# A four-layer decoder on eight cores: new first transfers and order in the latent stage, the last cross-attention scored by key with a bf16 bias, constants moved to GpSimd

## The chip, the cores and the metric

The kernel runs on the eight cores of one Trainium2 chip. Each core works on one batch element (128 tokens of 128 features), with all weights of its own, and the cores exchange nothing. The metric is the device time in microseconds of the slowest core. An engine here is TensorE (PE; its weight loads are listed as PEld), VectorE (DVE), ScalarE (ACT), GpSimd (POOL) or SyncE (SP).

## The reference, cut to what matters

Four decoder layers; each adds an attention, a cross-attention to a context of 128 tokens, and a feed-forward part to x, each behind a layer norm without weights:

```python
x = x + _L0_attn_ref(_layernorm(x), ...)       # latent attention, rope, causal
x = x + _L0_xattn_ref(_layernorm(x), ctx, ctx, ...)
x = x + _L0_ffn_ref(_layernorm(x), ...)        # 16 relu hinges for each of 64 features
x = x + _L1_attn_ref(_layernorm(x), ...)       # phase memory: running sums by position and by key
x = x + _L1_xattn_ref(...); x = x + _L1_ffn_ref(...)
x = x + _L2_attn_ref(...)                      # recurrence, 128 steps
x = x + _L2_xattn_ref(...); x = x + _L2_ffn_ref(...)
x = x + _L3_attn_ref(...)                      # 16 heads, sparse mask
x = x + _L3_xattn_ref(_layernorm(x), ctx, ctx, ...)
x = x + _L3_ffn_ref(...)                       # ternary weights, 8-bit activations
```

The parts that the change touches, shortened:

```python
# _L0_ffn_ref
h = relu(s[..., None] * W1 + b1); g = einsum('btmh,mh->btm', h, W2) + b2; out = g @ Wout + bout
# _L1_attn_ref, its end
blended = bw[..., 0:1] * pos_ret + bw[..., 1:2] * kv_ret       # then a layer norm and Wo
# _L3_xattn_ref
attn = einsum('bhqd,bhkd->bhqk', Q, K) * scale + bias          # bias[h] = -slope[h] * |i - j|
out = softmax(attn) @ V; return out @ Wo + bo
```

## The kernel before

One program is written per stage, with one list of instructions for each engine; `programs` holds them in the order of the layers, and each engine runs its lists one after the other. Nothing is scheduled by a planner: the order on each engine is the order of the code, and engines meet at semaphores that count named steps (`P.step`, `V.after`). The stages are L0a, L0x, L0f, L1a, L1x, L1f, L2a, L2x, L2f, L3a, L3x, L3f. Each begins when the last matmul of the stage ahead ("out") is in PSUM: VectorE takes statistics (line 200), ScalarE the inverse root (217, 219), VectorE normalises (206), TensorE transposes (242), VectorE copies the result (211). TensorE runs matmuls on zeros (`fill`, line 230, or 236 in the recurrence) while it would wait; their number at each place stands in the table `FILLS`.

Weights come in packs, each one transfer, issued by SP and ACT at the start: x, C (identity and two masks), ctx, R, L0, V0, rows, X0, L1, X1, L2 on SP, Q and U on ACT, later L3 and M2 (lines 669, 670 and 1771 to 1782).

Attention in most stages goes "by key": four matmuls give scores by query, one round of four heads each (line 397; 775 in L0a), from which VectorE takes the lowest of each row (491); POOL and, for the last round, VectorE split it into two bf16 parts (472, 474). Sixteen small matmuls give the scores again, turned (406), eight matmuls per round subtract the lowest (417), ScalarE takes the exponent of a round in one instruction (460), and TensorE sums (424) and weighs the values (432). Nothing has to be transposed then. L3x alone goes "by query": its bias ("alibi", f32, 512 columns a round) is added by f32 matmuls with the identity (265, 268); ScalarE takes 16 exponents with their sums (341), TensorE transposes the 16 tiles (293, 299), VectorE copies them (350, 366).

L0a, the latent stage: projections q and k (733, 735), two joined maps, the transposed context (747), four "rope" groups of four matmuls with maps of pack R (718), values (757), the query map (762), causal masks added by matmul, as [key, query] and turned (387, 391), and then attention by key. L0f adds residual and two biases by three matmuls (248, 250) ahead of the eight hinge matmuls (1069). L1a ends with line 1127 (position part times its weight), 1129 to 1134 and a layer norm.

## Time and profile before

| | |
|---|---|
| runs | 210.18, 210.21, 211.03 us; median 210.21 |
| profiled execution | 210.12 us, span of its slowest core (2) 208.3 us |
| spans of the eight cores | 205.6 to 208.3 us |
| busy on core 2 | PE 193.3 us (93%), DVE 99.3, ACT 83.3, POOL 29.4 |
| chain that ended last | PE 80%, DVE 10%, ACT 3%, issue 3% of the span |
| stages on core 2 | L0a to 23.2, L0x to 34.8, L0f to 40.8, L1a to 53.5, L1x to 64.4, L3a to 182.5, L3x to 196.4 |

TensorE's 93% is no bound by itself: 54.0 and 36.2 us of it are matmuls on zeros. What counts is the chain from stage to stage, so each stage has to be read by itself: what ended last ahead of each of its steps.

### The profile page before, as it was taken

How to read it: one execution, taken by the hardware profiler on the slowest of the kernel's cores; microseconds unless marked ns; L12 is line 12 of the kernel's file. 1: busy time of each engine (PE TensorE's matmuls, PEld its weight loads, DVE VectorE, ACT ScalarE, POOL GpSimd, SP SyncE). 2: the span in 40 equal slices, each digit the busy share in tenths (PEclk: the TensorE clock that was granted, in tenths of full speed). 3: DMA queues.
4: the chain of work that ended last, by engine and by line, in shares of the span. 5: the costliest groups of instructions: out<-in, count | busy, mean ns of one | idle time of the engine just before them, and what ended most of it. 6: DMA issues, size and time to landing. Idle time of an engine off the chain costs nothing.

```text
span 208.3 us, 5757 instructions; the slowest of 8 cores (205.6 to 208.3 us)
## 1 busy us (share of the span) xinstructions
PE 193.3 (93%) x2492; PEld 101.6 (49%) x2492; DVE 99.3 (48%) x282; ACT 83.3 (40%) x295; POOL 29.4 (14%) x72
## 2 busy tenths in 40 slices
PE   7999999999897899999999999999999998998973
PEld 2748666865483343333334333333574373854431
DVE  2167363647555733500704997000714955336654
ACT  3224525885145362333332333333555451519230
POOL 5002239069220001000001000000300000100000
PEclk9999999999999999999999999999999999999999
DMA  6992000499300000000000000000000000000000
GB/s 117 269 311 92 3 0 3 156 327 269 164 3 0 0 3 0 3 3 3 0 3 5 5 0 3 3 3 0 3 3 0 0 0 3 0 3 0 0 0 14
DMA packets 2191, 9.24 MB, mean 44 GB/s; under 512 B 243, under 2 KB 1267, under 8 KB 1779
## 3 DMA queue, kind: packets, MB, share of 16 engines
q1 hardware_dynamic: 1878, 8.55, 13.5%
q8 instruction: 19, 0.31, 0.7%
q10 hardware_dynamic: 288, 0.33, 0.6%
q14 instruction: 6, 0.05, 0.1%
HBM read 8.82 MB, written 0.07 MB: 43 GB/s over the span
## 4 chain that ended last, share of the span: by engine, by line
PE 80%; DVE 10%; ACT 3%; issue 3%; DMA 1%; POOL 1%; DVEq 0%; POOLq 0%
PE psum L236 16%; PE psum L1463 15%; PE psum L230 7%; PE psum L417 5%; PE psum L1700 3%; PE psum L424 2%; PE psum L397 2%; PE psum L406 2%; DMA residual<-in_x 1%; PE psum L265 1%; PE psum L1710 1%; PE psum L432 1%; PE psum L242 1%; DVE normed L206 1%; PE psum L1682 1%
## 5 line engine op out<-in xcount | busy, mean ns | idle before, releaser
L236 PE MATMUL psum<-zeros 128*32 128x320 bf16 x250 | 54.0, 297 | 0.0
L1442 ACT ACTIVATE scratch<-psum 128x1 f32<-128x1 f32 x128 | 21.9, 171 | 48.2 <-PE psum L1463 47.6
L1463 PEld LDWEIGHTS psum<-scratch,weights_L 128*32 128x32 f32 x1016 | 20.0, 108 | 43.2 <-ACT scratch L1442 42.5
L230 PE MATMUL psum<-zeros 128*128 128x512 bf16 x133 | 36.2, 399 | 1.0 <-DVE zeros L641 1.0
L1463 PE MATMUL psum<-scratch,weights_L 128*32 128x1 f32 x1016 | 30.8, 181 | 2.0
L230 PEld LDWEIGHTS psum<-zeros 128*128 128x128 bf16 x133 | 13.1, 104 | 15.0 <-issue 4.1
L460 ACT ACTIVATE probs<-psum 128x512 f32<-128x512 f32 x20 | 11.1, 598 | 19.0 <-PE psum L417 19.0
L186 ACT ACT_TABLE_LOAD x12 | 15.4, 1283 | 1.8 <-PEq L1985 1.6
L236 PEld LDWEIGHTS psum<-zeros 128*32 128x32 bf16 x250 | 15.5, 96 | 0.0
L491 DVE TENSOR_REDUCE lowest<-psum 128x4 f32<-128x512 f32 x20 | 12.5, 684 | 6.1 <-PE psum L397 4.1
L417 PE MATMUL psum<-minus,lowest 128*128 128x128 bf16 x160 | 11.1, 220 | 0.2 <-POOL lowest L474 0.2
L593 POOL TENSOR_TENSOR key_blocks_L<-keysT_L,weights_C 128x512 f32<-128x512 f32 x4 | 4.2, 1038 | 49.3 <-DVE keysT_L L580 29.6
L417 PEld LDWEIGHTS psum<-minus,lowest 128*128 128x128 bf16 x160 | 9.0, 98 | 2.1 <-POOL lowest L474 0.5
L217 ACT ACTIVATE log_var<-moments,ln_eps 128x1 f32<-128x1 f32 x11 | 3.2, 294 | 15.9 <-DVE moments L202 15.4
L472 POOL CAST lowest<-lowest 128x4 bf16<-128x4 f32 x15 | 2.8, 188 | 40.6 <-DVE lowest L491 39.4
L1700 PE MATMUL psum<-weights_M,normedT_padded 128*128 128x512 f32 x16 | 7.4, 604 | 0.0
L341 ACT ACTIVATE probs<-psum,lowest 128x128 f32<-128x128 f32 x16 | 5.6, 377 | 3.4 <-DVE lowest L355 3.4
L933 DVE COPY raw_qT<-psum 128x120 f32<-128x120 f32 x1 | 0.3, 282 | 13.3 <-PE psum L910 13.3
L424 PE MATMUL psum<-probs,sum_blocks 128*32 128x128 f32 x160 | 6.3, 276 | 0.0
L469 POOL TENSOR_SCALAR lowest<-lowest,rstd_wide 128x4 f32<-128x4 f32 x3 | 0.9, 298 | 35.4 <-DVE lowest L491 35.4
L206 DVE TENSOR_SCALAR normed<-psum,moments,rstd 128x128 f32<-128x128 f32 x9 | 3.7, 410 | 4.5 <-ACT rstd L219 4.5
L200 DVE BATCH_NORM_STATS2 stats<-psum 128x6 f32<-128x128 f32 x9 | 2.7, 300 | 6.1 <-PE psum L896 2.3
(412 smaller groups left out, 290.0 us busy)
## 6 DMA issues: line engine op xcount, KB each, us to landing
weights_L<-in_L SPq DMA_DIRECT2D x1, 2369.0 KB, 11.4
weights_M<-in_M SPq DMA_DIRECT2D x1, 2248.0 KB, 18.6
weights_X<-in_X SPq DMA_DIRECT2D x1, 1153.0 KB, 12.8
weights_L<-in_L SPq DMA_DIRECT2D x1, 613.0 KB, 9.7
weights_X<-in_X SPq DMA_DIRECT2D x1, 527.0 KB, 8.0
weights_L<-in_L SPq DMA_DIRECT2D x1, 448.0 KB, 13.1
weights_R<-in_R SPq DMA_DIRECT2D x1, 256.0 KB, 5.8
weights_V<-in_V SPq DMA_DIRECT2D x1, 224.0 KB, 6.4
```

The source lines that it names most:

```text
L186: act.preload_act_table_set(name)
L206: vec.tensor_scalar(normed[:], source, moments[:, 0:1], rstd[:], ALU.subtract, ALU.mult).then_inc(vec_done, V.step(f"{s}.xn"))
L230: pe.matmul(target, zeros16[:], over_slots(zeros16[:])[:, 0:target.shape[-1] // T], start=True, stop=True)
L236: pe.matmul(psum[32 * j:32 * j + 32, n, 0:5 * 64], zeros16[:, 0:32], zeros16[:, 0:64].unsqueeze(1).broadcast_to([128, 5, 64]), start=True, ...
L341: last = act.activation(probs[:, g, j], score_bank(g, j), ACT.Exp, bias=lowest[:, h:h + 1], scale=-1.0, accum_out=sums[:, h:h + 1])
L417: last = pe.matmul(scores_of(g)[:, j], lowest16[:, part, h:h + 1].broadcast_to([128, T]), minus16[:], start=False, stop=part == 1, skip_gr ...
L424: last = pe.matmul(psum[LAT * j:LAT * j + LAT, 2, 0:128], sum_blocks[:, LAT * g:LAT * g + LAT], probs[:, g, j], start=g == 0, stop=g == RO ...
L460: act.activation(probs[:, g].rearrange("p j k -> p (j k)"), bank(TURNED[g]), ACT.Exp, scale=-1.0).then_inc(act_done, A.step(f"{s}.exp{g}"))
L491: vec.tensor_reduce(lowest[:, SLOTS * g:SLOTS * g + SLOTS], slots(bank(g)), AXIS_X, ALU.min).then_inc(vec_done, V.step(f"{s}.lowest{g}"))
L1442: act.activation(states[:, t:t + 1], bank(2)[:, t:t + 1], ACT.Tanh).then_inc(state_made, 1)
L1463: last = pe.matmul(psum[32 * j:32 * j + 32, 2, t:t + 1], W("L2", "wh", 32 * j, 32), states[:, t - 1:t], start=False, stop=True, skip_group ...
L1700: pe.matmul(hidden_bank(e), normedT, W("M2", "experts", e * 2 * EH, 2 * EH), start=False, stop=True).then_inc(pe_done, P.step(f"{s}.hidden ...
```

## The change

- The identity comes in the transfer of x (128 KB instead of 64). Packs Q and U become one, with a narrower l2o (32 columns instead of 128); R holds only the maps of one head (64 + 64 columns) and the two masks, 67 KB, and is issued by ACT; POOL multiplies these maps by the slot mask into the four rope maps. SP then issues L0, V0, ctx, rows and the rest.
- In L0a the k matmul goes ahead of q, a bias product is taken in two steps, the context is transposed just ahead of the scores; the values and three fills (two before) go between the q ropes and the k ropes. Of the four turned causal masks two come behind the scores and two inside the shifts. There are 8 fills at the start instead of 9.
- In L0f the two bias matmuls go: b2 times wout is one matmul in L0x, copied by ScalarE; POOL adds bout to it and, later, both to the residual. TensorE waits for POOL there.
- In L1a the product of line 1127 goes to ScalarE, and VectorE takes the key products first.
- L3x goes by key: the bias is three bf16 parts. Two parts are added to the scores by query, all three to those by key, for round 0 ahead of the scores and for rounds 1 to 3 inside the shifts. Its output bias is added by POOL. Pack L3 grows from 4738 to 5890 columns.

```diff
@@ COLUMNS and FILLS @@
-    "C": [("identity", 128), ("slot", SLOTS), ("less", 2)],
-    "U": [("lat_k", 128), ("l2o", ROUNDS * LAT), ("wv", D), ("v_b", 1)],
-    "R": [("q_first", 128), ("q_second", 128), ("k_lat", 128), ("k_swap", 128)],
+          ("lat_k", 128), ("l2o", LAT), ("wv", D), ("v_b", 1)],
+    "R": [("q_maps", 2 * LAT), ("k_maps", 2 * LAT), ("slot", SLOTS), ("less", 2)],
-          [("alibi", H * T), ("gate", FF), ("up", FF), ("down", FF)],
+          [("xo_b", D), ("alibi", ALIBI_PARTS * H * T // 2), ("gate", FF), ("up", FF), ("down", FF)],
...
@@ by key, new @@
+        def alibi_parts(pe, n, g, parts, first=True):
+            tile = W("L3", "alibi").bitcast(BF16)
+            for part in range(parts):
+                at = (part * ROUNDS + g) * FF
+                pe.matmul(bank(n), ident16[:], tile[:, at:at + FF], start=first and part == 0, stop=False,
+                          skip_group_check=True)
...
             def shift(g):
+                if g in late_alibi:
+                    alibi_parts(pe, turned[g], g, ALIBI_PARTS, False)
+                if late_mask is not None and g not in masked:
+                    pe.matmul(bank(TURNED[g]), late_mask[:], over_slots(ident16[:]), start=False, stop=False,
+                              skip_group_check=True)
...
@@ latent stage, POOL and TensorE @@
+                pool.wait_ge(loaded["R"], 16)
+                pool.tensor_tensor(
+                    head_maps[:, 0:256].rearrange("p (j m l) -> p j m l", j=SLOTS, m=2),
...
+                    pool_done, G.step(f"{s}.q_maps"))
...
-                pe.wait_ge(loaded["R"], 16)
+                pe.wait_ge(pool_done, G.after(f"{s}.q_maps"))
                 pe.wait_ge(act_done, A.after(f"{s}.q"))
...
-                by_key_turned_masks(pe, causal16, range(ROUNDS))
+                pe.wait_ge(loaded["ctx"], 16)
+                pe.transpose(context_bank, context[:], ident).then_inc(pe_done, P.step("contextT"))
...
+                by_key_turned_masks(pe, causal16, (0, 1))
+                pe.wait_ge(act_done, A.after("contextT"))
...
-                by_key_tensor(pe, s, latent(q_map), latent(k_lat), values["self"], True, n)
+                by_key_tensor(pe, s, latent(q_map), latent(k_lat), values["self"], (0, 1), n, causal16)
...
@@ hinge feed-forward @@
+                pool.tensor_tensor(residual, residual, hinge_bias, ALU.add).then_inc(pool_done, G.step(f"{s}.residual"))
...
-                start_sum(pe, s, n, "hinge", [(W("X0", "b2", part=slice(0, M)).broadcast_to([M, T]),
-                                               W("X0", "wout", part=slice(0, M)))])
+                start_sum(pe, s, n, bias_added=True)
...
@@ phase memory @@
-                vec.wait_ge(vec_done, V.after(f"{s}.w_pos"))
-                ts(ret_cos, ret_cos, w_pos, None, ALU.mult).then_inc(vec_done, V.step(f"{s}.pos"))
...
+                act.wait_ge(vec_done, V.after(f"{s}.w_pos"))
+                act.activation(ret_cos, ret_cos, ACT.Copy, scale=w_pos).then_inc(act_done, A.step(f"{s}.pos"))
...
@@ last cross-attention, TensorE @@
+                    for g in range(ROUNDS):
+                        alibi_parts(pe, g, g, 2)
...
-                    bias(2)
+                    alibi_parts(pe, turned[0], 0, ALIBI_PARTS)
...
@@ L0x @@
+            pe.matmul(bank(5, 128), W("X0", "b2", part=slice(0, M)).broadcast_to([M, T]),
+                      W("X0", "wout", part=slice(0, M)), start=True, stop=True).then_inc(
+                pe_done, P.step("L0x.hinge_bias"))
```

TensorE in the latent stage, before, from the rope groups (weights_R) to the scores (the 16 matmuls on scratch) and the turned scores behind them; `causal,ident` and `ident,causal` are the two forms of the mask:

```order
L747 MATMUL psum<-weights_C,context 128x128
L718 MATMUL psum<-scratch,weights_R 128x128 x16
L230 MATMUL psum<-zeros 128x256 x2
L757 MATMUL psum<-scratch,normedT_padded 128x128
L762 MATMUL psum<-scratch,weights_V 64x512 x2
L387 MATMUL psum<-causal,ident 128x512 x3
L391 MATMUL psum<-ident,causal 128x512 x4
L387 MATMUL psum<-causal,ident 128x512
L775 MATMUL psum<-scratch 128x128 x16
L406 MATMUL psum<-scratch 128x128 x16
L443 MATMUL psum<-residual,weights_C 128x128
L417 MATMUL psum<-minus,lowest 128x128 x32
```

The same place after the change; L624 are the rope groups, L662 the values, L679 the context, L686 the scores:

```order
L624 MATMUL psum<-scratch 128x128 x8
L662 MATMUL psum<-scratch,normedT_padded 128x128
L232 MATMUL psum<-zeros 128x256 x3
L624 MATMUL psum<-scratch 128x128 x8
L672 MATMUL psum<-scratch,weights_V 64x512 x2
L259 MATMUL psum<-causal,ident 128x512 x3
L679 MATMUL psum<-residual_and_identity,context 128x128
L259 MATMUL psum<-causal,ident 128x512
L686 MATMUL psum<-scratch 128x128 x16
L263 MATMUL psum<-ident,causal 128x512 x2
L285 MATMUL psum<-scratch 128x128 x16
L327 MATMUL psum<-residual_and_identity 128x128
```

The values moved between the rope groups, the context behind three masks, and the turned masks behind the scores.

TensorE at the end of L0a and the start of L0x after the change, from the context's keys and values to the transpose (L244); before, the row L1645 is not there, and the others stand in the same order:

```order
L447 MATMUL psum<-contextT,weights_X 128x128
L451 MATMUL psum<-weights_X,contextT 128x128
L452 MATMUL psum<-rows,ones 128x128
L1645 MATMUL psum<-weights_X 128x128
L232 MATMUL psum<-zeros 128x512 x7
L244 MATMUL psum<-residual_and_identity,normed 128x128
```

One matmul has come in ahead of the seven fills, and the fills are still seven.

TensorE in L3x before, from its query matmul to the output matmul's neighbourhood; L265 is the f32 bias, L277 and L280 the scores, L293 and L299 the transposes:

```order
L862 MATMUL psum<-normedT_padded,weights_L 128x128
L265 MATMUL psum<-weights_L,weights_C 128x512
L277 MATMUL psum<-key_blocks_L,qT 128x256 x2
L280 MATMUL psum<-key_blocks_L,qT 128x512
L265 MATMUL psum<-weights_L,weights_C 128x512
L280 MATMUL psum<-key_blocks_L,qT 128x512 x2
L293 MATMUL psum<-weights_C,probs 128x128 x8
L307 MATMUL psum<-probsT,values_L 32x128 x4
L230 MATMUL psum<-zeros 128x512 x2
L293 MATMUL psum<-weights_C,probs 128x128 x4
L307 MATMUL psum<-probsT,values_L 32x128 x4
L299 MATMUL psum<-weights_C,probs 128x128 x2
```

After it; L270 is the bf16 bias, L276 the scores, L285 the turned scores, L301 the shifts:

```order
L765 MATMUL psum<-normedT_padded,weights_L 128x128
L270 MATMUL psum<-weights_L,ident 128x512 x3
L276 MATMUL psum<-key_blocks_L,qT 128x512 x4
L285 MATMUL psum<-qT,key_blocks_L 128x128 x16
L301 MATMUL psum<-minus,lowest 128x128 x8
L270 MATMUL psum<-weights_L,ident 128x512 x3
L301 MATMUL psum<-minus,lowest 128x128 x8
L270 MATMUL psum<-weights_L,ident 128x512 x3
L301 MATMUL psum<-minus,lowest 128x128 x8
L270 MATMUL psum<-weights_L,ident 128x512 x3
L301 MATMUL psum<-minus,lowest 128x128 x8
L308 MATMUL psum<-probs,sum_blocks 32x128 x4
```

The transposes are gone, and nine bias matmuls stand between the four groups of shifts.

## Rows read from the trace of the kernel before

**Rows 1.** Spans of two of the eight cores:

```profile
core 0: 205.6 us, clock 0.995
core 2: 208.3 us, clock 0.999
```

**Rows 2.** Timeline of core 0, TensorE, its first scores (start us, busy us, engine, line):

```profile
12.80 1.17 PE L775 MATMUL psum<-scratch 32*128 32x128 f32 x32
```

**Rows 3.** Timeline of core 2, TensorE in the latent stage, and its first two VectorE steps:

```profile
0.97 4.02 PE L230 MATMUL psum<-zeros 128*128 128x512 bf16 x9 [0.97 <-DVE zeros L641]
8.09 0.59 PE L741 MATMUL psum<-weights_Q,weights_U 128*128 128x1 f32 x2
8.82 0.48 PE L747 MATMUL psum<-weights_C,context 128*128 128x128 f32 x1
12.21 1.63 PE L762 MATMUL psum<-scratch,weights_V 128*64 128x512 f32 x4
13.78 0.82 PE L387 MATMUL psum<-causal,ident 128*128 128x512 bf16 x3
14.43 1.03 PE L391 MATMUL psum<-ident,causal 128*128 128x512 bf16 x4
15.61 1.17 PE L775 MATMUL psum<-scratch 32*128 32x128 f32 x32
18.08 2.29 PE L417 MATMUL psum<-minus,lowest 128*128 128x128 bf16 x32
...
3.86 0.29 DVE L200 BATCH_NORM_STATS2 stats<-residual 128x6 f32<-128x128 f32 x1 [2.64 <-DMA residual<-in_x]
14.13 0.69 DVE L663 TENSOR_TENSOR scratch<-scratch 128x512 f32<-128x512 f32 x1
```

**Rows 4.** Busy time by stretch, core 2; the last number is the DMA rate in GB/s:

```profile
2.00:4.00 2.00, 2.00 (x7) 0.67 (x5) 0.14 (x1) 0.91 (x1) 1.62 (x4) 1.00 1.17 237
```

**Rows 5.** Timeline of core 2, start of L0x:

```profile
24.01 1.69 PE L230 MATMUL psum<-zeros 128*128 128x512 bf16 x7
24.37 0.41 DVE L206 TENSOR_SCALAR normed<-psum,moments,rstd 128x128 f32<-128x128 f32 x1 [0.60 <-ACT rstd L219]
```

**Rows 6.** Timeline of core 2, L0f and the norm of L1a:

```profile
37.95 0.48 PE L250 MATMUL psum<-rows,ones 1*128 1x128 f32 x2
38.78 2.05 PE L1069 MATMUL psum<-scratch 128*128 128x128 f32 x16
39.84 1.28 ACT L186 ACT_TABLE_LOAD   x1
41.42 0.29 ACT L217 ACTIVATE log_var<-moments,ln_eps 128x1 f32<-128x1 f32 x1 [0.29 <-DVE weight_scales L537]
```

**Rows 7.** Timeline of core 2, end of L1a:

```profile
48.54 0.69 POOL L547 TENSOR_SCALAR scratch<-weights_X,weight_inverses 128x512 f32<-128x512 f32 x1
48.59 0.39 PE L1242 MATMUL psum<-scratch,weights_L 128*128 128x128 f32 x2
48.63 0.68 DVE L1127 TENSOR_SCALAR scratch<-scratch,small 128x128 f32<-128x128 f32 x1
49.42 0.29 DVE L1131 TENSOR_TENSOR scratch<-psum,scratch 128x128 f32<-128x128 f32 x1
```

**Rows 8.** Timeline of core 2, attention by key without a mask, L1x:

```profile
53.52 0.30 DVE L200 BATCH_NORM_STATS2 stats<-psum 128x6 f32<-128x128 f32 x1 [0.58 <-PE psum L1251]
59.21 2.28 PE L417 MATMUL psum<-minus,lowest 128*128 128x128 bf16 x32
63.85 0.49 PE L896 MATMUL psum<-weights_X,resultT 128*128 128x128 f32 x2 [0.16 <-DVE resultT L506]
```

**Rows 9.** Timeline of core 2, TensorE's shifts in L3a, then L3x from its statistics to its output matmul:

```profile
177.56 2.01 PE L417 MATMUL psum<-minus,lowest 128*128 128x128 bf16 x32
182.46 0.30 DVE L200 BATCH_NORM_STATS2 stats<-psum 128x6 f32<-128x128 f32 x1 [0.58 <-PE psum L896]
195.83 0.49 PE L896 MATMUL psum<-weights_L,resultT 128*128 128x128 f32 x2
```

More of the change, by code:

```diff
@@ L242, in ln_tensor, with start_sum @@
             pe.transpose(turn_bank, normed[:], ident).then_inc(pe_done, P.step(f"{s}.turn"))
-        def start_sum(pe, s, n, bias_row=None, more=()):
-            if s != "L0a":
+        def start_sum(pe, s, n, bias_row=None, more=(), bias_added=False):
+            if bias_added:
+                pe.wait_ge(pool_done, G.after(f"{s}.residual"))
+            elif s != "L0a":
                 pe.wait_ge(act_done, A.after(f"{s}.residual"))
-            pe.matmul(out_bank(n), ident, residual[:], start=True, stop=False)
+            pe.matmul(out_bank(n), ident, residual, start=True, stop=False)
@@ L270, in softmax_tensor_scores @@
-        def softmax_tensor_scores(pe, s, keys, key_ready, filled, between=lambda g: None):
-            for g in range(ROUNDS):
-                if g == 0:
-                    key_ready(pe)
-                part = slice(LAT * g, LAT * g + LAT)
-                if g == 0:
-                    for half in range(2):
-                        pe.matmul(pair_bank(half), qT[part], keys[part, PAIRS[half]], start=not filled,
-                                  stop=True).then_inc(pe_done, P.step(f"{s}.scores0" + "ab"[half]))
-                else:
-                    pe.matmul(bank(g), qT[part], keys[part].rearrange("p j k -> p (j k)"), start=not filled,
-                              stop=True).then_inc(pe_done, P.step(f"{s}.scores{g}"))
-                between(g)
-                if g < ROUNDS - 1:
-                    fill(pe, bank(4), FILLS[f"score{g}"])
@@ L331, in softmax_scalar @@
-        def softmax_scalar(act, s, before=lambda g: None):
-            for g in range(ROUNDS):
-                before(g)
-                if g:
-                    act.wait_ge(vec_done, V.after(f"{s}.lowest{g}"))
-                for j in range(SLOTS):
-                    h = SLOTS * g + j
-                    if g == 0 and j % 2 == 0:
-                        act.wait_ge(vec_done, V.after(f"{s}.lowest0" + "ab"[j // 2]))
-                    last = act.activation(probs[:, g, j], score_bank(g, j), ACT.Exp, bias=lowest[:, h:h + 1],
-                                          scale=-1.0, accum_out=sums[:, h:h + 1])
-                    if g == ROUNDS - 1 and j == 1:
-                        last.then_inc(act_done, A.step(f"{s}.exp{g}a"))
-                last.then_inc(act_done, A.step(f"{s}.exp{g}"))
@@ L731, in tensor @@
-                pe.wait_ge(loaded["Q"], 16)
+                for g in range(ROUNDS):
+                    part = slice(LAT * g, LAT * g + LAT)
+                    last = pe.matmul(bias_bank[part], W("Q", "l2o"), W("Q", "k_lat_b"), start=True, stop=True,
+                                     skip_group_check=True)
+                last.then_inc(pe_done, P.step(f"{s}.bias_first"))
+                fill(pe, bank(7), FILLS["turned"])
                 pe.wait_ge(vec_done, V.after(f"{s}.xnT"))
+                pe.matmul(k_bank, W("Q", "wk"), normedT, start=True, stop=True).then_inc(pe_done, P.step(f"{s}.k"))
@@ L800, in attention @@
             extra = extra or {}
+            turned = ALIBI_TURNED if alibi else TURNED
             def vector(vec):
@@ L894, in tensor @@
-                fill(pe, bank(3 if alibi is None else 0), FILLS["result"])
+                pe.wait_ge(act_done, A.after(f"{s}.residual"))
+                if mask is not None:
+                    by_key_turned_masks(pe, mask, (2,))
+                pe.wait_ge(vec_done, V.after(f"{s}.q"))
+                if mask is not None:
+                    by_key_turned_masks(pe, mask, (1,))
+                key_ready(pe)
+                by_query_tensor(pe, s, keys, alibi or mask is not None)
+                if mask is not None:
+                    by_key_turned_masks(pe, mask, (0, 3))
@@ new lines, in tensor @@
+                by_key_tensor(pe, s, lambda g, j: qT[LAT * g:LAT * g + LAT],
+                              lambda g, j: keys[LAT * g:LAT * g + LAT, j], table, range(ROUNDS) if mask is not None else (0,) if alibi else (),
+                              n if o_b and not alibi else None, turned=turned,
+                              late_alibi=(1, 2, 3) if alibi else ())
+                if alibi or not o_b:
+                    start_sum(pe, s, n, bias_row, bias_added=bool(o_b))
+                fill(pe, bank(3), FILLS["result"])
@@ L1403, in vector @@
             def vector(vec):
-                ln_vector(vec, s, residual[:], lambda e: e.wait_ge(vec_done, V.after(f"{before}.out")))
+                ln_vector(vec, s, residual, lambda e: e.wait_ge(vec_done, V.after(f"{before}.out")))
                 take_turned(vec, s)
```

325 lines of the change are left out of this document (119 added, 206 removed).

## The prediction, made before the changed kernel had run

> **What bounds the kernel now.** I read the spans of the cores first. They differ by 2.7 us (205.6 on core 0, 208.3 on core 2 [rows 1]), though all cores do the same work. The timelines of the two show where this arises: the first scores start at 12.80 on core 0 and at 15.61 on core 2 [rows 2, 3], a difference of 2.81, as large as that of the spans. After the first scores the cores run alike; the time is that of the core which leaves the start of the latent stage last. On core 2 the nine starting fills take 4.02 us, 0.43 each for 512 columns, which is TensorE at 1.2 GHz; the same width as a mask takes about 0.22 from 13.78 on, which is 2.4 GHz [rows 3]. In between TensorE was busy, but with small f32 products. So core 2 went through most of L0a at the lower clock.
>
> Then I read each touched stage by its timeline: what was ready, and what was waited for. In L0a the turned keys are ready at 14.13 + 0.69 = 14.82, but the scores start at 15.61, behind eight mask matmuls: TensorE's queue is late by 0.79 [rows 3]. At the start of L0x the normalised tile is ready at 24.37 + 0.41 = 24.78, and the seven fills run to 25.70 [rows 5]: TensorE is late again. In L0f the hinge matmuls start behind two bias matmuls, and 0.30 later than the end of the table load ScalarE takes the next log (39.84 + 1.28 = 41.12 against 41.42 [rows 6]). In L1a VectorE is the chain: its position product holds it while the key sums lie ready [rows 7]. L3x takes 195.83 - 182.46 = 13.37 us from its statistics to its output matmul, where an attention by key without bias (L1x) takes 63.85 - 53.52 = 10.33 [rows 8, 9].
>
> **The change part by part.** All terms are on the profiled execution: 210.12 us, of which the span is 208.3 and 1.8 lies outside it. Its time is 0.09 below the median of the runs, so I carry no correction.
>
> *L0a, the transfer of x.* It doubles to 128 KB. At 237 GB/s, what moved from 2 to 4 us [rows 4], 64 KB more is 0.27 us; if the larger pack Q, issued at the same time, takes turns with it, twice that. Bounds +0.27 and +0.54; I take +0.35. R is only 67 KB now and lands behind Q; POOL's two multiplies of 256 columns come after it. The nearest row is 0.69 for 512 columns [rows 7], so about 0.7 us for both, and the q ropes need them only after k, q and the joined maps. I cost POOL at nothing; the cover is the k and q matmuls and their copies. If R lands late, each us late is a us on the path.
>
> The same rows show another price for that multiply. VectorE's product of 128 columns (line 1127) started while POOL's instruction ran (48.54 to 49.23), took 0.68 and ended just behind it [rows 7]. The Trainium skill (SBUF — State Buffer, "SBUF: two separate sides") says that VectorE and GpSimd share one pair of ports that is locked for a whole instruction and that the other fully waits; the row agrees. By that rule the first normalisation of L0a, which reads and writes SBUF, would wait for a map multiply that is running: up to about 0.35 more, and a sum that much higher. I do not know whether they meet, and leave it in the range.
>
> *L0a, the front.* The context transpose (0.48) and the two-pass bias product (0.59) stand between the joined maps and the ropes [rows 3]. The transpose leaves; the bias product goes ahead into the wait for the transposed norm, but now pushes the k matmul there. Bounds nothing and -1.07; I take -0.6. One fill of 256 columns more between the rope groups costs half of 0.43, +0.2. The values only change places with the k ropes. Together -0.4.
>
> *L0a, the masks.* Four turned masks stood before the scores: from 14.43 to 15.30, where the next mask starts by its matmul row [rows 3] (four times 0.22), 0.87. The context transpose (about 0.35 at the higher clock) takes their place. The scores cannot gain more than the 0.79 that they were late, so -0.5 (0 to -0.79). The four masks are not gone: two stand between the scores and the turned scores, two inside the shifts. TensorE's queue there was full from 15.61 to 18.08 + 2.29 = 20.37 but for short waits on the lowest values, so of 0.87 between 0.43 and 0.87 comes back; I take +0.55. L0a in all: +0.35 - 0.4 - 0.5 + 0.55 = 0. The start gains little, since what is taken from ahead of the scores is paid behind them.
>
> *L0x.* One f32 matmul with a short contraction is added ahead of seven unchanged fills. Two such in L0f take 38.78 - 37.95 = 0.83 [rows 6], so 0.41 each. The fills already end 0.92 behind the tile that they wait for [rows 5], so all of it is on the path: +0.41. Nothing later in the stage has slack to give it back; its chain (copy, query, scores) is serial.
>
> *L0f.* The two bias matmuls go (0.83), but TensorE waits for POOL to add to the residual. One addition of 128 columns is at most the 0.69 of the 512-column instruction [rows 7]; it starts with the residual copy, beside the two input matmuls. So the hinges start between 0.83 earlier and a little later. ScalarE's table load ends only 0.30 before the log it now serves, whatever the hinges do [rows 6]. So -0.30, with 0.1 on the other side.
>
> *L1a.* VectorE's key products start at 49.42; the key sums are done at 48.59 + 0.39 = 48.98 [rows 7]. With the position product gone to ScalarE, which is idle then, they start at about 49.03: -0.39. One small product now stands behind them instead of ahead: +0.05. So -0.34 (-0.45 to 0). ScalarE's product of 128 columns begins behind the root and has some 0.8 us until the blend.
>
> *L3x.* By key without bias is 10.33. Added are nine bf16 matmuls of 512 columns inside the shifts, 0.215 each as the masks [rows 3]: 1.93. The shifts in L1x took 2.28 with their waits for POOL and VectorE, in L3a, where the queue was full, 2.01 [rows 8, 9]; these waits (0.27) vanish under the added matmuls: 1.66. Three more stand between query and scores, 0.64, against two fills (0.43) there before in L1x: +0.2, of which half hides behind the query copy. Sum 10.33 + 1.66 + 0.1 = 12.09 against 13.37: -1.28. The eight early bias matmuls (1.7 us) take the place of f32 ones that cover the norm already; the cover is statistics, root and normalisation, and should they outlast it, each 0.1 is on the path. Bounds: the three exponents of the tail could come to be waited for (+0.6), or half of the bias could hide (-0.8). The residual's bias by POOL lies beside ten us of other work.
>
> *Larger pack L3, rows, memsets.* The pack lands long before the recurrence is over, some 80 us; nothing.
>
> **Sum:** 0 + 0.41 - 0.30 - 0.34 - 1.28 = -1.51, and 210.12 - 1.51 = 208.6 us.
>
> **The rivals.**
>
> *The clock comes later.* With 8 fills of 0.43 the first burst ends at 4.39 instead of 4.99, and x lands later, so TensorE idles about 1 us before its first transpose, where core 2 idled 0.47 [rows 3]. Core 2 had such a gap and then ran at 1.2 GHz until 13.78. For it: less work ahead of the scores, and a longer gap. Against it: that core already shows a late rise, and the slowest core alone counts. The price: the stretch from the scores to the end of the shifts, 4.76 us at 2.4 GHz [rows 3], would double where TensorE bounds it; with three quarters at the lower clock +3.6, so 212.2. It decides from 2.7 us of that stretch at 1.2 GHz (then the time passes 211.26). The Trainium skill (TensorE: Matmul & The Clock Gate, "What's actually happening") says that the halved clock is the default and that activity lifts it; the starting fills at 0.43 agree.
>
> *L3x gives nothing.* The stage by key with twelve bias matmuls becomes as long as by query: the shifts wait for the bias, the exponents for the shifts. For it: TensorE was full in this stretch in L3a. Against it: 13.37 is 3.04 above L1x, and 1.9 is all that the matmuls can add. Time 208.6 + 1.28 = 209.9, no change.
>
> *The start gains more.* No core stays at the lower clock as long as core 2, or the front keeps all of its bounds: -1.07 + 0.2 - 0.79 + 0.43 + 0.27 = -0.96 for L0a: 207.6; if the worst core is also quicker by half of the 2.7 that cores differ, 206.9.
>
> *The change adds its waits only:* R or the maps late by 1 us, with no gain in the front: 210.0, inside the middle.
>
> **How the numbers follow.** The forecast has a chance of 0.58, with a range of its own from 207.7 to 209.4; about a tenth of it lies within 0.5% of before. The clock rival has 0.12, no gain in L3x or late maps 0.18 together, the larger gain 0.12. A difference of 0.5% is 1.05 us, about what a measurement of this kernel tells from no change: faster means below 209.16, slower above 211.26. Faster: 0.52 + 0.12 = 0.64. Same: 0.06 + 0.18 = 0.24. Slower: 0.12. The range reaches from 207.2, half into the larger gain, to 210.0, which takes in the middle case and leaves out the clock rival.
>
> **What would show it right or wrong.** On the slowest core, the time from the first statistics to the scores: about 11.2 (from 11.75); the stretch from scores to the last shift longer by 0.5. In L0x the fills end some 1.3 us behind the normalised tile. In L0f the log starts right at the end of the table load. Line 1127's successor on VectorE is gone and the key products start 0.4 after the last key sum's matmul began. L3x takes about 12.1 from statistics to output matmul, without a gap before its shifts. The prediction is wrong if the shifts or scores of L0a run at 0.43 per 512 columns on the slowest core, if L3x takes over 13, or if the q ropes wait for POOL.

## The result, and the profile after

The changed kernel takes 211.86 us (median of 10 runs, 211.21 to 212.19); the kernel before, beside it, 210.30 (10 runs, 208.59 to 211.87). The ratio is 1.0077, with a 95% interval from 1.0056 to 1.0097: slower by 0.8%, where 208.6 was forecast. Ratios, spreads over executions and the times in brackets, here and below, leave out executions in which a die was disturbed. Each ratio is against the kernel before as it ran beside that kernel (medians 209.3 to 210.3), so it is not the quotient by 210.30.

The spans of the profiled execution (211.94 us), three of the eight cores, against 205.6 and 208.3 [rows 1]:

```profile
core 0: 208.1 us, clock 0.989
core 2: 210.2 us, clock 0.979
core 6: 207.1 us, clock 0.980
```

Every core shows a lower clock than core 2 did before (0.999). Where, is read first from the busy time of core 2 by stretches of 2 us, of the changed kernel (busy us of PE, PEld, DVE, ACT, POOL, then the granted clock, DMA share, GB/s):

```profile
42.00:44.00 2.00, 1.43 (x8) 0.63 (x7) 0.71 (x3) 1.93 (x4) 0.00 (x0) 1.00 1.13 342
44.00:46.00 2.00, 2.00 (x12) 1.45 (x11) 0.69 (x3) 1.00 (x3) 1.84 (x3) 0.61 0.85 247
46.00:48.00 2.00, 2.00 (x11) 1.94 (x11) 0.74 (x3) 1.97 (x6) 1.91 (x2) 0.50 0.92 283
48.00:50.00 2.00, 2.00 (x6) 0.65 (x5) 0.60 (x3) 1.50 (x3) 1.82 (x3) 0.50 1.06 334
50.00:52.00 2.00, 2.00 (x9) 1.35 (x8) 0.47 (x4) 0.00 (x0) 1.92 (x2) 0.68 1.00 296
```

and of the kernel before, the same core and stage:

```profile
44.00:46.00 2.00, 2.00 (x16) 1.68 (x16) 1.10 (x5) 1.62 (x3) 1.91 (x3) 1.00 1.00 341
46.00:48.00 2.00, 2.00 (x11) 1.19 (x11) 0.96 (x5) 1.97 (x6) 1.91 (x2) 1.00 1.07 276
```

From 44 us on TensorE is busy without a break, but for nearly 7 us of it at 0.50, which is 1.2 GHz. Between 48 and 50 it gets 6 matmuls done. What it did ahead of the fall stands in the timeline of the same core:

```profile
38.16 0.39 PE L964 MATMUL psum<-normedT_padded,weights_X 128*128 128x128 f32 x2
38.27 0.46 POOL L955 TENSOR_TENSOR residual_and_identity<-residual_and_identity,scratch 128x128 f32<-128x128 f32 x1
38.78 0.49 PE L252 MATMUL psum<-residual_and_identity 128*128 128x128 f32 x2 [0.24 <-POOL residual_and_identity L955]
39.19 2.02 PE L973 MATMUL psum<-scratch 128*128 128x128 f32 x16
40.59 1.28 ACT L188 ACT_TABLE_LOAD   x1
41.88 0.29 ACT L219 ACTIVATE log_var<-moments,ln_eps 128x1 f32<-128x1 f32 x1
42.12 0.60 PE L232 MATMUL psum<-zeros 128*128 128x512 bf16 x2
42.91 0.33 PE L244 MATMUL psum<-residual_and_identity,normed 128*128 128x128 f32 x1 [0.19 <-DVE normed L208]
44.17 0.39 PE L1118 MATMUL psum<-normedT_padded,weights_L 128*128 128x128 f32 x2
44.40 0.59 PE L1119 MATMUL psum<-normedT_padded,weights_L 128*128 128x128 f32 x2
44.92 0.69 PE L1122 MATMUL psum<-normedT_padded,weights_L 128*64 128x128 f32 x2
```

The two bias matmuls of [rows 6] are gone. In their place TensorE waits 0.24 for GpSimd (line 955), and 0.19 for the normalised tile of L1a, which it did not before. L0f ends earlier, but the log starts at 41.88, right at the end of the table load. Two products of equal shape at 44.17 and 44.40 then take 0.39 and 0.59: the clock falls between them.

The second place is the latent stage. Core 2 after, against [rows 3]:

```profile
0.97 3.59 PE L232 MATMUL psum<-zeros 128*128 128x512 bf16 x8 [0.97 <-DVE zeros L529]
4.17 0.29 DVE L202 BATCH_NORM_STATS2 stats<-residual_and_identity 128x6 f32<-128x128 f32 x1 [2.94 <-DMA residual_and_identity<-in_x]
5.76 0.45 PE L244 MATMUL psum<-residual_and_identity,normed 128*128 128x128 f32 x1 [1.20 <-DVE normed L208]
11.35 1.24 PE L624 MATMUL psum<-scratch 32*128 32x128 f32 x16
15.29 1.17 PE L686 MATMUL psum<-scratch 32*128 32x128 f32 x32
20.13 0.61 PE L301 MATMUL psum<-minus,lowest 128*128 128x128 bf16 x8
```

The k ropes (the second group of line 624, 16 matmuls) take 1.24. In kernels that follow they take 0.73, so this is TensorE at 1.2 GHz again. On core 2 the granted-clock column stays at 1.00 through the front, though the starting fills run at 1.2 GHz, so the level is read from durations there. In the changed kernel all eight cores have 1.21 to 1.24 at the k ropes, but they come there by two ways. On cores 0, 1, 2 and 7 the first transpose, too, is slow (0.45): the clock has not risen. On cores 3 to 6 the transpose takes 0.30, at 2.4 GHz, behind a wait of 1.11 to 1.79, and the clock falls afterwards, which the column does show. Core 5:

```profile
6.00:8.00 2.00, 2.00 (x32) 1.69 (x31) 0.65 (x2) 0.82 (x3) 1.52 (x3) 0.78 1.02 243
10.00:12.00 2.00, 2.00 (x21) 1.37 (x21) 0.94 (x3) 0.46 (x2) 0.00 (x0) 0.50 1.03 299
```

The stages are compared below by the time from the start of one stage's first statistics to the next stage's (BATCH_NORM_STATS2 in the timeline), over the eight cores of the profiled execution; for L1a, to those of its second norm. "x" is the start of the first statistics, the mean of the cores; 1.8 us outside the span are in the time. The profiled executions of start_ten and root_scalar took 209.93 and 211.05; in that of root_scalar the granted clock of cores 4 and 5 was 0.81 in L3x, and their 14.4 goes with it.

| kernel | time, us | ratio to before (95%) | x | L0a | L0x | L0f | L1a | L3x |
|---|---|---|---|---|---|---|---|---|
| before | 210.30 | | 3.48 | 17.2–19.4 | 11.5 | 6.07 | 9.78 | 13.90 |
| changed | 211.86 | 1.0077 (1.0056–1.0097) | 4.34 | 17.7–19.5 | 11.9 | 5.70 | 9.78–12.62, five cores above 11 | 12.59 |
| hinge_alone | 212.04 (211.87) | 1.0130 (1.0059–1.0200) | 3.24 | 17.3–20.1 | 11.9 | 5.70 | 9.87–13.02, three above 11 | 13.90 |
| hinge_back | 210.42 (210.04) | 1.0035 (0.9991–1.0080) | 4.25 | 16.5–19.4 | 11.5 | 6.07 | 9.70 | 12.59 |
| gap_filled | 210.26 (210.09) | 1.0027 (0.9989–1.0065) | 4.07 | 16.5–20.2 | 11.9 | 5.70 | 9.79 | 12.59 |
| l3x_alone | 208.71 (207.73) | 0.9934 (0.9890–0.9978) | 3.25 | 17.0–18.0 | 11.5 | 6.07 | 9.78 | 12.59 |
| start_ten | 209.93 (209.07) | 0.9947 (0.9892–1.0001) | 4.33 | 16.5–19.0 | 11.9 | 5.70 | 9.78 | 12.59 |
| x_split | 209.99 (209.27) | 0.9976 (0.9930–1.0021) | 3.87 | 16.5–21.1 | 11.9 | 5.70 | 9.78 | 12.59 |
| root_scalar | 209.38 (209.13) | 0.9990 (0.9949–1.0032) | 3.25 | 17.1–20.3 | 11.5 | 6.07 | 9.63 | 12.59, two cores 14.4 (clock 0.81) |
| ten_old_hinge | 209.61 (209.46) | 0.9963 (0.9909–1.0018) | 4.09 | 16.5–19.4 | 11.5 | 6.07 | 9.63 | 12.59 |
| start_thirteen | 207.02 | 0.9900 (0.9862–0.9937) | 4.25 | 16.5–17.6 | 11.5 | 6.07 | 9.70 | 12.59 |
| start_sixteen | 207.62 | 0.9920 (0.9889–0.9952) | 4.14 | 16.7–18.1 | 11.5 | 6.07 | 9.70 | 12.59 |
| quiet_gpsimd | 206.84 | 0.9907 (0.9866–0.9949) | 4.22 | 16.5–17.2 | 11.5 | 6.07 | 9.38 | 12.59 |
| l3x_eleven | 206.98 | 0.9907 (0.9873–0.9942) | 3.26 | 17.2–18.2 | 11.5 | 6.07 | 9.78 | 12.59 |
| start_only | 208.96 | 0.9967 (0.9928–1.0005) | 4.08 | 16.5–17.8 | 11.9 | 5.70 | 9.78–12.62, two above 11 | 12.59 |
| start_and_gap | 207.08 | 0.9895 (0.9862–0.9928) | 4.20 | 16.5–17.5 | 11.9 | 5.70 | 9.79 | 12.59 |

### The profile page after: what moved, and what is told of

The parts are those of the page before. It is cut to its first block, busy times and chain, and to the rows that moved or that the text cites. A ratio compares the mean times of both kernels' runs of the same rounds, so it can differ in the third digit from the quotient of the medians.

```text
span 210.2 us, 5907 instructions; the slowest of 8 cores (207.1 to 210.2 us)
## 1 busy us (share of the span) xinstructions
PE 194.5 (93%) x2577; PEld 104.0 (50%) x2577; DVE 95.6 (45%) x274; ACT 81.5 (39%) x272; POOL 33.1 (16%) x83
## 4 chain that ended last, share of the span: by engine, by line
PE 81%; DVE 7%; ACT 5%; issue 3%; DMA 2%; POOL 1%; DVEq 0%; POOLq 0%
PE psum L238 16%; PE psum L1369 14%; PE psum L232 9%; PE psum L301 5%; PE psum L1606 3%; PE psum L308 3%; PE psum L276 3%; PE psum L270 2%; PE psum L285 2%; DMA residual_and_identity<-in_x 2%; PE psum L316 2%; PE psum L1616 1%; PE psum L244 1%; PE psum L624 1%; DVE normedT_padded L213 1%
## 5 line engine op out<-in xcount | busy, mean ns | idle before, releaser
L232 PE MATMUL psum<-zeros 128*128 128x512 bf16 (+1 forms) x129 | 36.0, 410 | 1.0 <-DVE zeros L529 1.0
L344 ACT ACTIVATE probs<-psum 128x512 f32<-128x512 f32 x24 | 13.5, 597 | 25.0 <-PE psum L301 24.9
L375 DVE TENSOR_REDUCE lowest<-psum 128x4 f32<-128x512 f32 x24 | 15.0, 684 | 7.1 <-PE psum L276 5.4
L301 PE MATMUL psum<-minus,lowest 128*128 128x128 bf16 x192 | 13.5, 220 | 0.6 <-POOL lowest L358 0.6
L301 PEld LDWEIGHTS psum<-minus,lowest 128*128 128x128 bf16 x192 | 11.3, 98 | 3.2 <-POOL lowest L358 1.1
L477 POOL TENSOR_TENSOR key_blocks_L<-keysT_L,weights_R 128x512 f32<-128x512 f32 x4 | 4.2, 1041 | 49.9 <-DVE keysT_L L464 29.6
L356 POOL CAST lowest<-lowest 128x4 bf16<-128x4 f32 x18 | 3.4, 188 | 44.3 <-DVE lowest L375 42.8
L390 DVE TENSOR_TENSOR resultT<-psum,inversesT 128x128 f32<-128x128 f32 x5 | 1.5, 292 | 14.1 <-PE psum L316 14.1
L308 PE MATMUL psum<-probs,sum_blocks 128*32 128x128 f32 x192 | 7.6, 276 | 0.0
```

What stands on the lines that cost most here:

```text
L232: pe.matmul(target, zeros16[:], over_slots(zeros16[:])[:, 0:target.shape[-1] // T], start=True, stop=True)
L301: last = pe.matmul(scores_of(g)[:, j], lowest16[:, part, h:h + 1].broadcast_to([128, T]), minus16[:], start=False, stop=part == 1, skip_gr ...
L308: last = pe.matmul(psum[LAT * j:LAT * j + LAT, 2, 0:128], sum_blocks[:, LAT * g:LAT * g + LAT], probs[:, g, j], start=g == 0, stop=g == RO ...
L344: act.activation(probs[:, g].rearrange("p j k -> p (j k)"), bank(turned[g]), ACT.Exp, scale=-1.0).then_inc(act_done, A.step(f"{s}.exp{g}"))
L375: vec.tensor_reduce(lowest[:, SLOTS * g:SLOTS * g + SLOTS], slots(bank(g)), AXIS_X, ALU.min).then_inc(vec_done, V.step(f"{s}.lowest{g}"))
```

## The experiments

### What makes the clock fall in L1a

**gap_filled** puts a fill into each of the two new gaps:

```diff
-memory=2,
+memory=3, gap=1,
+                fill(pe, bank(3), FILLS["gap"])
                 start_sum(pe, s, n, bias_added=True)
```

> The changed kernel with two more fills of 512 columns: one in L0f between the two input matmuls and the residual matmul (where TensorE waits 0.24 us for GpSimd), one in L1a's wait for its normalised tile (0.19 us of idle time). Theory A (the hinge change takes work from TensorE in L0f, the gaps let its clock fall to 1.2 GHz in L1a, 11.3 to 12.6 us instead of 9.79): with the gaps full L1a takes 9.8 to 9.9 on all eight cores, L0f and L1a at most 0.1 longer each, and the time is 211.9 less 2.4 = 209.4 (core 2 loses 2.84, core 7 then is the slowest with 1.57 less). Rival B (the later start of the latent stage, x landing 0.85 later and the front at 1.2 GHz, is what sets the clock's fall further on): L1a still 11.3 on several cores, time 211.9. Rival C (the fall comes by chance in one execution): either, without relation to the kernel.

**hinge_back** takes the hinge part back, **hinge_alone** makes it alone in the kernel before:

```diff
-                start_sum(pe, s, n, bias_added=True)
+                start_sum(pe, s, n, "hinge", [(W("X0", "b2", ...), W("X0", "wout", ...))])
```

> The changed kernel with the hinge network's bias as before: two bias matmuls in L0f, none in L0x, no addition by GpSimd. Theory A: L0x 11.54, L0f 6.07, L1a 9.79 on all cores (no 11.3), time about 209.4. Rival B: L0x 11.54 and L0f 6.07 too, but L1a stays at 11.3 on several cores, time 211.9. Rival C: no relation.

> The kernel before with the hinge network's change alone (bias product in L0x, no bias matmuls in L0f, GpSimd adds to the residual). Theory A: L0x 11.95, L0f 5.70, and L1a 11.3 or more on several cores, since the clock falls; time 210.2 + 0.04 + 1.6 = 211.8 where the slowest core is among them, 210.3 to 213. Rival B: L0x and L0f as said, L1a 9.78 everywhere, time 210.3. Rival C: no relation.

Both without the gaps and without the hinge part L1a is back at 9.7 to 9.8 on all eight cores; with the hinge part alone, in a kernel whose start is untouched, three cores take 11.6 to 13.0. Over all the profiles of this document, 10 of the 24 cores of the three kernels with open gaps (the changed kernel, hinge_alone, start_only) have an L1a above 11, and none of the 104 of the other thirteen is above 9.8. Theory A holds, B and C fall. In gap_filled, core 2, the two gaps are filled and products of the same shape as those above keep their 0.39:

```profile
38.49 0.38 PE L232 MATMUL psum<-zeros 128*128 128x512 bf16 x1
38.89 0.49 PE L252 MATMUL psum<-residual_and_identity 128*128 128x128 f32 x2
42.23 0.82 PE L232 MATMUL psum<-zeros 128*128 128x512 bf16 x3
44.29 0.39 PE L1119 MATMUL psum<-normedT_padded,weights_L 128*128 128x128 f32 x2
44.51 0.39 PE L1120 MATMUL psum<-normedT_padded,weights_L 128*128 128x128 f32 x2
```

In hinge_alone, core 0, the clock falls as in the changed kernel:

```profile
40.00:42.00 2.00, 1.60 (x9) 1.38 (x9) 0.73 (x4) 1.36 (x3) 0.83 (x2) 0.84 0.89 284
42.00:44.00 2.00, 2.00 (x9) 1.48 (x8) 0.26 (x2) 1.43 (x3) 1.91 (x2) 0.50 1.00 332
```

Which of the two gaps matters more was not tried, nor whether the idle time or the smaller amount of work brings the fall. The time of gap_filled, 210.26 (210.09), misses the 209.4 expected: its worst core has 20.2 in L0a, so the start had to be taken apart too.

### What the change to L3x gives alone

**l3x_alone** is the kernel before with the stage by key, three bf16 parts and the bias of the output by GpSimd:

```diff
-                  alibi=W("L3", "alibi"))
+                  alibi=True, o_b=("L3", "xo_b"))
```

> The kernel before with L3x alone by key, its bias in three bf16 parts and the output bias added by GpSimd. Every theory: L3x 12.6 instead of 13.9, all else as before, L1a 9.78; time 210.2 - 1.3 = 208.9. If the gain is given back at the end of the program (the quantised network after it waits for something else), 210.2.

Measured 208.71 (207.73), ratio 0.9934, L3x 12.59 on all cores. The gain stays.

### What keeps the clock low in L0a

**start_ten** and, without the hinge part and with one small product of L1a moved, **ten_old_hinge**; **x_split** brings x early instead:

```diff
-FILLS = dict(turned=1, ropes=3, ..., start=8, ...
+FILLS = dict(turned=1, ropes=3, ..., start=10, ...
```

```diff
-                sync.dma_start(residual_and_identity[:], x_dram).then_inc(loaded["x"], 16)
+                sync.dma_start(residual, x_dram[:, 0:D]).then_inc(loaded["x"], 16)
+                sync.dma_start(ident, x_dram[:, D:D + 128]).then_inc(loaded["ident"], 16)
```

> The kernel gap_filled (210.3) with ten starting fills instead of eight. Theory D (eight fills end 1 to 2 us ahead of the first transpose, and TensorE enters the front of L0a at 1.2 GHz: with nine fills the first transpose took 0.30 us on five of eight cores, with eight 0.45 on six of eight): first transpose 0.30 on most cores, L0a 16.5 to 17.7 us instead of 19.0 to 20.2, time 210.3 - 1.6 = 208.7. Rival E (the clock in L0a follows from x landing late, not from the fills): L0a stays at 19, time 210.3.

> The changed kernel with the hinge bias as before (hinge_back, 210.4), ten starting fills, and the root product by ScalarE. Theory D and G: L0a 16.5 to 17.7, L0x 11.5, L0f 6.07, L1a 9.3 to 9.4, L3x 12.6; time 210.4 - 1.6 - 0.35 = 208.4. By rival E L0a 19 and 210.0; by rival H L1a 9.6 to 9.7.

> The kernel gap_filled with x and the identity in two transfers of 64 KB, x first, both on SP's queue; eight fills as there. Theory D: the first statistics start at 3.3 (mean over the cores) instead of 4.1, but the front stays at 1.2 GHz on most cores, L0a 19, so the time gains what x gains, 210.3 - 0.8 = 209.5. Rival E: with x earlier the clock rises as before, L0a 17.5, time 208.0. Rival F (x is late since pack Q is larger, and not by its own size): statistics still at 4.1, time 210.3.

With ten fills the k ropes take 0.73 on six cores of eight in start_ten and on seven in ten_old_hinge. The odd core (L0a 19.4 in ten_old_hinge) sets the time, so it gains little. In start_ten the two odd cores are those on which the first statistics start last (5.12 and 5.35; 4.56 at most on the others), so the wait for x seems to count beside the length of the burst. x_split falls between its theories: x lands only 0.20 earlier (3.87 against 4.07; with x in one transfer of 128 KB the kernels lie between 4.07 and 4.34), so the size of x seems the smaller part of its delay; a smaller Q was not tried. Three cores keep 0.73 at the k ropes, where gap_filled has one, so the earlier x helps from the other end of the wait. Five cores of eight have an L0a of 16.5 to 17.7, two at the lower clock 19.3 and 19.4, and core 6 has 21.1, for a reason of its own that the last section shows.

**start_thirteen** and **start_sixteen** are hinge_back with more fills; **l3x_eleven** is l3x_alone with eleven instead of nine:

> The changed kernel with the hinge bias as before (hinge_back, 210.4) and thirteen starting fills. With ten, one core of eight still went through the front at 1.2 GHz (L0a 19.4) or lost the clock in the gap ahead of a late x (18.9), and the slowest core sets the time (209.6). Theory D: thirteen fills, which end at 5.3 to 6.6, close the gap to the first transpose: all cores 16.5 to 17.3 in L0a, X and L0a together at most 21.8, time 207.3. Rival I (whether the clock rises is a matter of the core, not of the fills, from ten on): one or two cores at 19, time 209.6.

> As start_thirteen with sixteen fills, which end at 5.9 to 7.9. Theory D: no core at 1.2 GHz in the front, but on cores whose clock rises late the fills hold up the first transpose by up to 1 us: L0a 16.5 to 17.8, time 207.3 to 208. Rival I: one or two cores at 19, time 209.6 or more.

> The kernel before with L3x alone by key (l3x_alone, 208.7) and eleven starting fills instead of nine. Theory D: no core starts the front at 1.2 GHz; the later fall at 8 to 12 us, which has nothing to do with the start, stays: L0a 16.9 to 18.2 on all cores, none at 19 or 20, time 208.0 to 208.4. Rival I: as l3x_alone, 208.7, or later by what the fills hold up the transpose (0.4).

No core is left at the lower level in the front, in any of the three: D holds, I falls. Sixteen fills hold up the first transpose and lose 0.6 to thirteen. l3x_eleven went beyond what was expected: 206.98, and its executions lie between 206.69 and 207.37, where those of l3x_alone, with nine fills, go from 206.49 to 208.84 (the intervals of the two ratios overlap). So the kernel before, too, lost time to its start, more in one execution than in the next.

### Where the gain of the new order in L1a went

Behind the key products of L1a, core 4 of the changed kernel, which kept its clock (the place of [rows 7]):

```profile
48.48 0.29 DVE L1031 TENSOR_TENSOR scratch<-psum,scratch 128x128 f32<-128x128 f32 x1 [0.29 <-PE psum L1148]
48.78 1.93 POOL L434 TENSOR_SCALAR scratch<-scratch 128x512 f32<-128x512 f32 x1
48.88 0.53 DVE L1034 TENSOR_TENSOR small<-small 128x1 f32<-128x1 f32 x1
49.33 0.28 DVE L1036 TENSOR_TENSOR scratch<-scratch 128x128 f32<-128x128 f32 x1
```

A product of one column takes 0.53, begun 0.10 into a multiplication on GpSimd. **root_scalar** gives it to ScalarE (on l3x_alone, with the new order), **quiet_gpsimd** keeps it and moves GpSimd's multiplication away (on start_thirteen):

```diff
-                tt(w_kv, w_kv, root, ALU.mult).then_inc(vec_done, V.step(f"{s}.w_kv_root"))
+                act.activation(w_kv, w_kv, ACT.Copy, scale=root).then_inc(act_done, A.step(f"{s}.w_kv_root"))
```

```diff
+                if i == 1 and second_after:
+                    engine.wait_ge(vec_done, V.after(second_after))
```

> The kernel l3x_alone (208.7) with L1a in the new order, and besides the 128x1 product of the weight with the root by ScalarE instead of VectorE. In the changed kernel that product took 0.53 us on VectorE between the key products and their sum (0.15 before), which is what ate the gain of the new order (L1a 9.70 against 9.78). Theory G (the 0.53 belongs to that product at that place): L1a 9.3 to 9.4, time 208.3. Rival H (GpSimd's multiplication that starts at that moment holds up whatever VectorE does then): the sum behind it takes longer by 0.3 to 0.4, L1a 9.6 to 9.7, time 208.6.

> start_thirteen with one wait more: GpSimd begins the second matrix of its rounding behind VectorE's blend of L1a, so that none of its multiplications runs beside the key products and their sum. Theory H (a VectorE product between two SBUF tiles takes 0.52 instead of 0.15, or 0.54 instead of 0.28, where GpSimd's multiplication of 512 columns has just begun): the root product takes 0.15, L1a 9.70 - 0.37 = 9.33, and the gain of 0.34 that was forecast for the new order is there; time 0.35 under start_thirteen. Rival J (the wait is the engine's own, behind the root from ScalarE): the product keeps its 0.5, L1a 9.70. If GpSimd, now later by 2 us, holds up the network L1f or the next addition to the residual, the stage after L1a is longer by as much.

In root_scalar the sum behind takes the delay over (core 3):

```profile
47.41 1.93 POOL L565 TENSOR_SCALAR scratch<-scratch 128x512 f32<-128x512 f32 x1
47.62 0.54 DVE L1131 TENSOR_TENSOR scratch<-scratch 128x128 f32<-128x128 f32 x1
```

and in quiet_gpsimd it is gone (core 4; GpSimd begins behind the blend):

```profile
46.94 0.15 DVE L1031 TENSOR_TENSOR small<-small 128x1 f32<-128x1 f32 x1
47.06 0.29 DVE L1033 TENSOR_TENSOR scratch<-scratch 128x128 f32<-128x128 f32 x1
47.91 0.69 POOL L433 TENSOR_SCALAR scratch<-weights_X,weight_inverses 128x512 f32<-128x512 f32 x1 [1.93 <-DVE scratch L1035]
```

L1a is 9.38 on all eight cores, and 9.70 in start_thirteen; 9.63 in root_scalar, whose time, with L0a of up to 20.3, says nothing of L1a. G and J fall, H holds. L1a's own second norm becomes 0.14 longer (3.01 against 2.87, the multiplication now runs beside it), so 0.18 is left. The times agree (206.84 against 207.02), but so small a difference is within their noise; that H holds rests on the rows. It is the fastest kernel of the case, but start_thirteen, l3x_eleven and start_and_gap lie within 0.25 of it, and their intervals overlap.

### How the miss divides

**start_only** and **start_and_gap** are the changed kernel, nothing undone, with thirteen starting fills, the second with the two fills of gap_filled:

> The changed kernel, nothing undone, with thirteen starting fills instead of eight. If the two falls of the clock (front of L0a, and L1a) are each caused where they stand: L0a 16.5 to 17.6 on all cores (17.7 to 19.5 before), L1a still 11.3 or more on several cores, time 207.0 + 0.4 - 0.3 + 1.57 = 208.7 to 210. If the fall in L1a was a consequence of the start: L1a 9.79 everywhere, time 207.2.

> The changed kernel, nothing undone, with thirteen starting fills and the two fills of gap_filled in L0f and L1a. If the two falls of the clock are the whole of the miss: L0a 16.5 to 17.6, L0x 11.95, L0f 5.7, L1a 9.79, L3x 12.6 on all cores, time 207.0 + 0.41 - 0.37 + 0.09 = 207.1 to 207.4. If something else is in it that shows in no stage: over 208.

start_only keeps the fall in L1a (two cores, 11.25 and 12.62), start_and_gap has none, and takes 207.08, as expected if the two falls are the whole of it. Of the 4.8 us between it and the changed kernel, 2.9 go with the start (211.86 - 208.96) and 1.9 with the two fills (208.96 - 207.08). By the ratios, which set each kernel against the kernel before beside it, the parts are smaller, 1.1% (2.3 us) and 0.7% (1.5 us). These parts are what the fills win, not the miss itself, since the start of the kernel before was at fault too. Core 2 of start_and_gap shows the front at 2.4 GHz:

```profile
0.97 4.32 PE L232 MATMUL psum<-zeros 128*128 128x512 bf16 x13 [0.97 <-DVE zeros L529]
5.76 0.30 PE L244 MATMUL psum<-residual_and_identity,normed 128*128 128x128 f32 x1 [0.46 <-DVE normed L208]
9.30 0.73 PE L624 MATMUL psum<-scratch 32*128 32x128 f32 x16
12.30 1.17 PE L686 MATMUL psum<-scratch 32*128 32x128 f32 x32
```

The first transpose starts at the same 5.76 as in the changed kernel, the scores at 12.30 instead of 15.29.

## Why the prediction was wrong, point by point

**How the miss adds up on core 2,** the slowest core of both profiled executions: its span grew by 1.9 (208.3 to 210.2), where -1.51 was said. x and L0a together give +0.38 (0 was said), L0x +0.36 (+0.41), L0f -0.37 (-0.30), L1a +2.84 (-0.34) and L3x -1.31 (-1.28). So of the 3.4 us of miss 3.2 stand in L1a and 0.4 in L0a; the other three came out 0.15 shorter than said.

**L0f, the step that failed most.** Its own term was right: -0.30 was said, L0f is 0.37 shorter, and 0.09 of it is given back where L1a's log waits for the table load, as said. What it left out is what the removed 0.83 us of TensorE's work does to the engine's clock. The waits that take its place were costed by who stands behind them, and the fall that follows a stage later (1.6 to 2.8 us on the cores that it meets in the changed kernel) stood in no rival.

**L0a, the clock.** The rival "the clock comes later" had the cause, the shorter burst and the longer gap. It got 0.12, on the argument that the slowest core was at the lower level anyway, which held for core 2 (+0.38). It put the price between scores and shifts, where there is none: the last eight shift matmuls take 0.61 in the changed kernel, and in [rows 3] the four groups of eight take 2.29. The price is in the front, and it falls on all cores: before, seven of eight were at 2.4 GHz by the second of the input products (line 735, 0.39; 0.64 on core 2), though four of these lost it again in the ropes (line 718, 1.81 to 1.98, against 1.47 on the three that kept it). With thirteen fills it is bought back. By the Trainium skill (TensorE: Matmul & The Clock Gate, "What's actually happening") the lower level is the default and activity lifts it; eight against thirteen fills agree.

**L0a, the sum.** x was said to land 0.35 later: 0.31 on core 2, but 0.86 in the mean. Halving the transfer gave back 0.20 (x_split); that the larger Q and what is issued beside it make the rest was not tried. "First statistics to scores about 11.2" was met on core 2 (15.29 - 4.17 = 11.12), at the lower clock; at the higher one it is 8.1. Scores to the last shift were to be longer by 0.5, and are by 0.69 (5.45 against 4.76). GpSimd's maps cost nothing, as said: on core 2 the multiply for the q ropes ends at 7.53, and they start at 8.82. With the front at 2.4 GHz on all cores the term was right: x and L0a together are 21.07 in the mean of the cores in start_and_gap, 20.96 in l3x_eleven, so the rewrite of L0a is worth about nothing, as summed.

**L0x.** +0.41 was said, 0.36 to 0.46 measured on the eight cores, 0.40 in the mean. The tile is normalised at 24.74 + 0.41 = 25.15, and the fills end 1.34 behind it, as said (1.3):

```profile
24.74 0.41 DVE L208 TENSOR_SCALAR normed<-psum,moments,rstd 128x128 f32<-128x128 f32 x1 [0.60 <-ACT rstd L221]
24.80 1.69 PE L232 MATMUL psum<-zeros 128*128 128x512 bf16 x7
```

**L1a.** -0.34 was said. The key products do start 0.43 behind the key sums' matmul on a core that keeps its clock (48.48 in the rows above, 48.05 for the matmul), but the order gives 0.08 to 0.09 (9.70 against 9.78). The term overlooked GpSimd: it costed the small product behind the sums at 0.05 more, and this one now falls on the first 0.1 us of a multiplication on GpSimd. quiet_gpsimd shows the -0.32 that was meant.

**L3x.** -1.28 was said, -1.31 measured; from statistics to output matmul 197.64 - 185.58 = 12.06, where 12.09 was said, against [rows 9]. "Without a gap before its shifts" was wrong: 0.41 stands there, where L1x has the residual's matmul (line 443, 0.48), which comes behind the sums now. It costs nothing against L1x: statistics to the first shift take 191.38 - 185.58 = 5.80, where L1x has 5.69 [rows 8] and +0.1 was said, and from there to the output matmul it is 6.26 against 4.64, +1.62 where +1.66 was said. So both parts of the sum held.

```profile
185.58 0.30 DVE L202 BATCH_NORM_STATS2 stats<-psum 128x6 f32<-128x128 f32 x1 [0.58 <-PE psum L795]
191.38 0.62 PE L301 MATMUL psum<-minus,lowest 128*128 128x128 bf16 x8 [0.41 <-POOL lowest L358]
197.64 0.49 PE L795 MATMUL psum<-weights_L,resultT 128*128 128x128 f32 x2
```

With both falls removed the changed kernel stands 2.2 us under the kernel before by its ratio (0.9895), more than the 1.5 forecast. The base itself was not at its best: core 2 before, from which all terms were taken, spent its front at 1.2 GHz, and that loss goes with the same fills.

## What to carry to other kernels

TensorE's fills and small bias products are part of what holds its clock: before one is removed, or a wait is put where it stood, look at TensorE's idle time from there on, and give the gap a fill. Where eight cores run the same program, one core in eight that misses the higher clock sets the time, so a burst is sized for the unluckiest core, not for the median; sixteen fills, three more than were needed here, lost 0.6 us again. And an instruction that moves on VectorE is costed by what GpSimd does at its new place.

## What the runs showed of the hardware

GpSimd can hold up VectorE for longer than its own instruction, if more follow. In x_split the masks landed early, so that GpSimd's map multiplies met the first normalisation of L0a. Core 6:

```profile
4.72 0.61 POOL L604 TENSOR_TENSOR scratch<-weights_R 128x256 f32<-128x256 f32 x1 [2.07 <-DMA weights_R<-in_R]
5.25 1.71 DVE L208 TENSOR_SCALAR normed<-residual_and_identity,moments,rstd 128x128 f32<-128x128 f32 x1 [0.60 <-ACT rstd L221]
5.29 0.61 POOL L609 TENSOR_TENSOR scratch<-weights_R 128x256 f32<-128x256 f32 x1
5.84 1.04 POOL L615 MEMSET values_L<- 128x544 f32 x2
7.11 0.45 PE L244 MATMUL psum<-residual_and_identity,normed 128*128 128x128 f32 x1 [2.54 <-DVE normed L208]
```

The normalisation takes 1.71 instead of 0.35; it ends at 6.96, just behind the second memset (6.88), and this core's L0a is 21.1. It had started 0.08 before the first multiply ended. On cores 0, 2 and 3 of the same execution it started 0.24 to 0.31 into that multiply, and was held only to its end: it took 0.38 to 0.45 and ended 0.08 to 0.09 behind the multiply, though the second one followed there too. Core 2, whose first multiply runs from 4.88 to 5.49:

```profile
5.12 0.45 DVE L208 TENSOR_SCALAR normed<-residual_and_identity,moments,rstd 128x128 f32<-128x128 f32 x1 [0.60 <-ACT rstd L221]
```

So the long hold was seen once, and what decides between the two is not shown. The prediction had allowed 0.35 for the meeting; in the changed kernel it happened on no core (0.34 or 0.35 on all eight). In L1a the hold is shorter than GpSimd's instruction: the product of two SBUF tiles that starts 0.10 into a multiplication of 1.93 ends 0.63 into it, and the next sum runs beside the rest at its usual 0.28.

The Trainium skill (SBUF — State Buffer, "SBUF: two separate sides") says that VectorE's instructions of some kinds, those with two inputs in SBUF among them, and GpSimd's share a pair of ports, and that whichever starts first has it for its whole instruction. Cores 0, 2 and 3 of x_split agree; core 6 is held over three more instructions; VectorE's held instructions in L1a end 1.2 to 1.3 us ahead of GpSimd's, and there the measurement decides.
